# Second attention's rotation: one sine product instead of two, the exchange of halves in the sum, and values copied by ScalarE

## The edit

The table of sines changes its signs and their order, the sine product is one instruction, and GpSimd adds each half from the other half of `prod`. The values are copied from PSUM by ScalarE into one of three buffers (before: by VectorE into `qkr`, and from there by GpSimd into one of two). With it come five smaller changes: the bias products of `qkv` and `lg` become one for both tiles and come first; those of `ao` come first; VectorE's splitting of the biases moves from its beginning to the second step; VectorE reduces `bm4`, `bm5`, `am4` and `am5` ahead of `layernorm_a`; the scratch memory of dynamic DMAs is set to 8192.

```diff
-    sb = np.concatenate([-np.sin(ang), np.sin(ang)], -1)
+    sb = np.concatenate([np.sin(ang), -np.sin(ang)], -1)
...
-        vb = [sb(f"vb{u}", [P, NT, HKV, DB]) for u in range(2)]
+        vb = [sb(f"vb{u}", [P, NT, HKV, DB]) for u in range(3)]
...
             def add_rotary(s, t):
                 for i in range(3):
-                    emptied(pool, s, f"p{t}{i}")
+                    if i == 2:
+                        pool.wait_ge(prod_b, NT * (s + AHEAD["PB"]) + t + 1)
+                    else:
+                        emptied(pool, s, f"p{t}{i}")
                     w = 512 if i < 2 else HKV * DB
-                    part = qkr[:, t, 512 * i:512 * i + w]
-                    nc.gpsimd.tensor_tensor(part, part, prod[:, (3 * t + i) % 2, 0:w], ALU.add).then_inc(add_in, 1)
+                    part, turned = (x.rearrange("p (h a d) -> p h a d", a=2, d=DB // 2) for x in
+                                    (qkr[:, t, 512 * i:512 * i + w], prod[:, (3 * t + i) % 2, 0:w]))
+                    for a in range(2):
+                        ins = nc.gpsimd.tensor_tensor(part[:, :, a], part[:, :, a], turned[:, :, 1 - a], ALU.add)
+                    ins.then_inc(add_in, 1)
...
-                    nc.gpsimd.tensor_copy(vb[u][:, :, :, :].rearrange("p t k d -> p t (k d)"), qkr[:, :, QB:]) \
-                        .then_inc(v_in, 1)
...
+                nc.tensor.matmul(o[:, 0:NT * E].rearrange("p (t e) -> p t e", t=NT), ones3[:, :],
+                                 rb3.unsqueeze(1).broadcast_to([P, NT, E]), start=True, stop=False,
+                                 skip_group_check=True)
                 for t in range(NT):
-                    nc.tensor.matmul(o[:, E * t:E * (t + 1)], tokens_T(s)[:, P * t:P * (t + 1)], rw[:, :],
-                                     start=True, stop=False)
-                    mm = nc.tensor.matmul(o[:, E * t:E * (t + 1)], ones3[:, :], rb3, start=False, stop=True)
+                    mm = nc.tensor.matmul(o[:, E * t:E * (t + 1)], tokens_T(s)[:, P * t:P * (t + 1)], rw[:, :],
+                                          start=False, stop=t == NT - 1, skip_group_check=True)
...
-                    if i == 2:
-                        nc.vector.tensor_copy(qkr[:, t, QB:], ps_r[:, b, w:])
                     nc.vector.tensor_tensor(heads(qkr[:, t, 512 * i:512 * i + w], 0, DB), heads(src, 0, DB),
                                             tab(0, 0, DB), ALU.mult)
-                    nc.vector.tensor_tensor(heads(m2, 0, half), heads(src, half, DB), tab(1, 0, half), ALU.mult)
-                    nc.vector.tensor_tensor(heads(m2, half, DB), heads(src, 0, half), tab(1, half, DB),
-                                            ALU.mult).then_inc(free[b], 1)
+                    nc.vector.tensor_tensor(heads(m2, 0, DB), heads(src, 0, DB), tab(1, 0, DB),
+                                            ALU.mult).then_inc(prod_b if i == 2 else free[b], 1)
...
-                maxima(s, 2, 4)
+                maxima(s, 2, 6)
+                own_maxima_a(s, 4, 6)
                 if "TA" in on:
                     layernorm_a(s)
                 if "PB" in on:
                     normed(n, x1_all[:, NT * n:NT * (n + 1), :])
-                maxima(s, 4, 6)
-                own_maxima_a(s, 4, 7)
+                own_maxima_a(s, 6, 7)
...
+            def take_v(s, t):
+                n, b = s + AHEAD["PB"], RING.bank(s, f"p{t}2")
+                act.wait_ge(prod_b, NT * n + t + 1)
+                nc.scalar.activation(vb[n % 3][:, t, :, :].rearrange("p k d -> p (k d)"), ps_r[:, b, HKV * DB:],
+                                     ACT.Copy).then_inc(free[b], 1)
...
                 neg_max_a(s, 1)
+                if "PB" in on:
+                    take_v(s, 0)
                 take_weights(s, 1)
...
                     take_values_a(s, 0)
                 if "PB" in on:
+                    take_v(s, 1)
                     high_parts(s, 0, 0, 2)
...
-    nc = bacc.Bacc("TRN2", target_bir_lowering=False, num_devices=1)
+    nc = bacc.Bacc("TRN2", target_bir_lowering=False, num_devices=1, dynamic_dma_scratch_size=8192)
```

More of the change, by code:

```diff
@@ L406, in build @@
         add_in = sem("add_in")
-        v_in = sem("v_in")
+        prod_b = sem("prod_b")
         hi_in = sem("hi_in")
@@ L735, in project_out_a @@
             def project_out_a(s):
+                o = [fill(s, f"ao{t}")[:, 0:C] for t in range(NT)]
                 for t in range(NT):
[L738 to L743, removed]
+                    nc.tensor.matmul(o[t], ones3[:, :], bo3, start=True, stop=False)
+                emptied(pe, s, "ot0")
+                emptied(pe, s, "ot1")
+                for t in range(NT):
+                    nc.tensor.matmul(o[t], oTa[:, P * t:P * (t + 1)], woa[:, :], start=False, stop=True) \
+                        .then_inc(full, 1)
             def four_banks(kind):
@@ L819, in project_a @@
                 k = QA + DA
-                for t in range(NT):
-                    nc.tensor.matmul(o[:, k * t:k * (t + 1)], xT_a[:, P * t:P * (t + 1)], wa[:, :],
-                                     start=True, stop=False)
-                    if s == FIRST:
+                if s == FIRST:
+                    for t in range(NT):
+                        nc.tensor.matmul(o[:, k * t:k * (t + 1)], xT_a[:, P * t:P * (t + 1)], wa[:, :],
+                                         start=True, stop=False)
                         mm = nc.tensor.matmul(o[:, k * t:k * (t + 1)], one_row, bias[0:1, 0:k], start=False, stop=True)
-                    else:
-                        mm = nc.tensor.matmul(o[:, k * t:k * (t + 1)], ones3[:, :], ba3, start=False, stop=True)
+                else:
+                    nc.tensor.matmul(o[:, 0:NT * k].rearrange("p (t k) -> p t k", t=NT), ones3[:, :],
+                                     ba3.unsqueeze(1).broadcast_to([P, NT, k]), start=True, stop=False,
+                                     skip_group_check=True)
+                    for t in range(NT):
+                        mm = nc.tensor.matmul(o[:, k * t:k * (t + 1)], xT_a[:, P * t:P * (t + 1)], wa[:, :],
+                                              start=False, stop=t == NT - 1, skip_group_check=True)
                 mm.then_inc(full, 1)
@@ L1003, in values @@
                 o = fill(s, f"bv{i}")
+                if i == 0:
+                    for t in range(NT):
+                        emptied(pe, s - AHEAD["PB"], f"p{t}2")
                 pe.wait_ge(probs_b, s * E_B + (1, 2, NCH - 1, NCH)[i])
@@ L1008, in values @@
                         hk = 2 * pair + b
-                        mm = nc.tensor.matmul(o[DB * b:DB * (b + 1), :], vb[s % 2][:, kt, hk, :],
+                        mm = nc.tensor.matmul(o[DB * b:DB * (b + 1), :], vb[s % 3][:, kt, hk, :],
                                               pt_b(kind)[:, G * hk:G * (hk + 1), :], start=j == 0,
@@ L1110, in routing_step @@
                 maxima(s, 0, 2)
-                pe.wait_ge(v_in, s + 1)
                 values(s, 0)
@@ L1362, in _ @@
             nc.vector.memset(one_row, 1.0).then_inc(bias_in, 1)
[L1363 to L1371, removed]
             dve.wait_ge(prep, 2)
@@ L1491, in rotate @@
                         dve.wait_ge(add_in, at - 1)
-                    if at % 6 == 0 and n:
-                        dve.wait_ge(v_in, n)
                     w, nh = (512, 8) if i < 2 else (HKV * DB, HKV)
-                    half = DB // 2
                     def heads(ap, lo, hi):
@@ L1565, in normed, with split_biases @@
                 ins.then_inc(xn_in, 1)
+            def split_biases():
+                dve.wait_ge(first_bias, 48)
+                dve.wait_ge(late_bias, 32)
+                nc.vector.tensor_copy(bias3[:, :], bias[:, :]).then_inc(bias_in, 1)
+                dve.wait_ge(bias_in, 2)
+                for k, rows in enumerate((slice(RG, 2 * RG), slice(2 * RG, P), slice(2 * RG, P))):
+                    nc.vector.tensor_tensor(bias[rows, :], bias[rows, :], bias3[rows, :], ALU.subtract).then_inc(bias_in, 1)
+                    dve.wait_ge(bias_in, 2 * k + 3)
+                    nc.vector.tensor_copy(bias3[rows, :], bias[rows, :]).then_inc(bias_in, 1)
+                    dve.wait_ge(bias_in, 2 * k + 4)
             def second_step(s):
+                split_biases()
                 maxima_a(s, 0, 12)
```

## The program it belongs to

```
def _neg_half(x):
    x1, x2 = jnp.split(x, 2, axis=-1)
    return jnp.concatenate([-x2, x1], axis=-1)
q = (x @ wq).reshape(b, t, HQ, K)       # HQ = 16, K = 64
k = (x @ wk).reshape(b, t, HKV, K)      # HKV = 4
v = (x @ wv).reshape(b, t, HKV, V)      # V = 64
q = q * cos + _neg_half(q) * sin
k = k * cos + _neg_half(k) * sin
```

## Where the time went without the edit

| | |
|---|---|
| time, median of 3 (lowest to highest) | 522.4 us (520.34 to 522.84) |
| the profiled execution: time, span | 520.61 us, 518.8 us |
| busy: TensorE, VectorE, ScalarE, GpSimd | 86%, 72%, 45%, 32% |
| share of the chain that ended last: TensorE, VectorE, ScalarE | 61%, 20%, 6% |
| cosine product 128x512 and 128x256, mean | 680 ns, 414 ns |
| each half of the sine products, 128x256 and 128x128, mean | 411 ns, 280 ns |
| GpSimd sum 128x512 and 128x256, mean | 1280 ns, 732 ns |
| GpSimd copy of the values, 128x512, mean | 610 ns |
| bias product 128x144 of `qkv` (14 of them), 128x8 of `lg` (16) | 226 ns, 166 ns |

### Profiler output for the unedited kernel

How to read it: one execution, slowest core, us unless ns; L and a number is a source line. 1 busy time by engine, 2 the same in 40 slices (tenths; PEclk the granted TensorE clock), 3 DMA queues, 4 the chain that set the end, 5 groups by cost and what they waited for, 6 DMA issues and landing times.

```text
span 518.8 us, 8905 instructions
## 1 busy us (share of the span) xinstructions
PE 444.8 (86%) x3236; PEld 257.7 (50%) x3236; DVE 371.3 (72%) x1014; ACT 233.0 (45%) x448; POOL 165.0 (32%) x205
## 2 busy tenths in 40 slices
PE   3857676999999999899999999989988979889920
PEld 1423434555455655555564656446444437566620
DVE  3536588967896796888689867948985537665785
ACT  1252623485385257427543852654253330544431
POOL 5113150420243042314122430403413656062541
PEclk9989989899999999999999999999999989899975
DMA  7600000000003002100300030030080162023224
GB/s 204 206 2 1 2 2 2 1 2 2 2 4 81 2 4 52 33 1 4 83 2 4 3 81 2 4 79 6 3 232 15 50 166 88 1 71 110 71 68 96
DMA packets 18905, 23.88 MB, mean 46 GB/s; under 512 B 2438, under 2 KB 15182, under 8 KB 17966
## 3 DMA queue, kind: packets, MB, share of 16 engines
q1 hardware_dynamic: 15116, 18.19, 13.3%
q0 software_dynamic: 1648, 4.07, 2.9%
q10 hardware_dynamic: 2098, 1.05, 0.7%
HBM read 16.71 MB, written 6.28 MB: 44 GB/s over the span
## 4 chain that ended last, share of the span: by engine, by line
PE 61%; DVE 20%; ACT 6%; DMA 5%; issue 5%; POOL 2%; ACTq 1%; POOLq 0%; DVEq 0%
PE ps_r L1009 7%; PE ps_r L1034 6%; PE ps_r L722 5%; PE ps_st L1281 5%; PE ps_st L973 4%; PE ps_r L884 4%; PE ps_r L785 4%; PE ps_r L861 3%; PE ps_r L1022 3%; DMA xs_dram<-x_all,sidx 3%; DVE rmax_a L1379 3%; DVE rmax L1379 2%; PE ps_r L1301 2%; DVE qbuf L1520 2%; PE ps_r L988 2%
## 5 line engine op out<-in xcount | busy, mean ns | idle before, releaser
L614 POOL TENSOR_TENSOR qkr<-qkr,prod 128x512 f32<-128x512 f32 (+1 forms) x48 | 52.5, 1098 | 163.6 <-DVE prod L1508 163.4
L1379 DVE TENSOR_REDUCE rmax_a<-ps_r 128x2 f32<-128x512 f32 (+1 forms) x96 | 62.7, 685 | 42.1 <-PE ps_r L861 42.1
L1379 DVE TENSOR_REDUCE rmax<-ps_r 128x2 f32<-128x512 f32 (+1 forms) x96 | 62.4, 682 | 13.1 <-PE ps_r L988 8.6
L722 PE MATMUL ps_r<-cbt 128*128 128x256 bf16 (+1 forms) x192 | 63.1, 329 | 7.5 <-ACT qbuf L2019 2.8
L1973 ACT ACTIVATE pt<-ps_st 128x1024 f32<-128x1024 f32 x48 | 47.1, 1020 | 29.1 <-PE ps_st L973 29.1
L653 POOL TENSOR_TENSOR oT<-pvb,oT 128x1024 f32<-128x1024 f32 x14 | 33.0, 2381 | 70.5 <-DMA oT<-inv_dram 70.5
L1964 ACT ACTIVATE pt<-ps_st 128x1024 f32<-128x1024 f32 x48 | 46.6, 1024 | 15.7 <-PE ps_st L769 15.5
L2057 ACT ACTIVATE pvb<-ps_r 128x512 f32<-128x512 f32 x32 | 19.0, 596 | 70.4 <-PE ps_r L1009 70.3
L1009 PE MATMUL ps_r<-pt,vb 128*64 128x512 f32 x192 | 49.4, 621 | 0.3 <-ACT pt L1973 0.2
L722 PEld LDWEIGHTS ps_r<-cbt 128*128 128x128 bf16 x192 | 18.8, 98 | 56.3 <-issue 38.7
L861 PE MATMUL ps_r<-kq_a 128*128 128x512 f32 x84 | 42.0, 536 | 0.0
(11 more groups left out here) (251 smaller groups left out, 915.9 us busy)
## 6 DMA issues: line engine op xcount, KB each, us to landing
oT<-inv_dram SPq DMA_DIRECT2D x14, 512.0 KB, 6.3
xs_dram<-pvb SPq DMA_DIRECT2D x1, 2048.0 KB
pt<-in_L_ffn_w SPq DMA_DIRECT2D x2, 1024.0 KB, 7.3
ys_dram<-qkr SPq DMA_DIRECT2D x14, 128.0 KB, 2.0
qkr<-xs_dram POOLq DMA_DIRECT2D x4, 256.0 KB, 4.4
x_all<-in_L_attn_x ACTq DMA_DIRECT2D x1, 896.0 KB, 7.9
pvb<-xs_dram POOLq DMA_DIRECT2D x3, 256.0 KB, 4.3
out<-x_all SPq DMA_DIRECT2D x1, 640.0 KB, 3.8
```

The lines of the kernel that those rows point to most:

```text
L614: nc.gpsimd.tensor_tensor(part, part, prod[:, (3 * t + i) % 2, 0:w], ALU.add).then_inc(add_in, 1)
L722: nc.tensor.matmul(o[:, :, P * (i >= 4):], ident_b, qmask.unsqueeze(1).broadcast_to([P, heads, P]), start=True, stop=False, skip_group_che ...
L1379: nc.vector.tensor_reduce(heads_of(i), ps_r[:, b, :].rearrange("p (h k) -> p h k", h=4 if i < 4 else 2), AX.X, ALU.max).then_inc(free[b], 1)
```

## A guess before measuring

TensorE was taken to bound the long middle steps, VectorE the two filling steps. Gains of 1.5, 1.5 and 2.5 us against losses of 2.5 and 1 us sum to -2 us: 520.4 us, range 516 to 524.5.

## Timing with the edit

Slower: a run takes 1.1% more time than it did.

The changed kernel takes 527.62 us (median of 20 executions, 525.12 to 530.84) beside 521.63 us (median of 20, 518.82 to 526.49) before: a ratio of 1.0106, 95% interval 1.0082 to 1.0131, slower by some 5.5 us. The profiled executions differ a little less: spans of 523.2 and 518.8 us, 4.4 us apart. TensorE's mean granted clock does not set the two kernels apart: it was 0.949 to 0.971 over the executions of the changed kernel, and 0.949 to 0.969 over 19 of the kernel before.

What follows compares the result with a forecast made beforehand.

Steps and rivals of the forecast that it cites:

- Where time is made: Middle steps: TensorE sets the time (busy 45.76 of 46 us); work taken from VectorE counts only where TensorE waits.
- The price of ScalarE's copies: Second value copy ahead of `high_parts` delays the subtractions by 0.55 us a step; two thirds counted in seven steps: +2.5 us.
- its worst case: Whole 0.55 us plus 0.4 us for `p02`'s bank hit TensorE in seven steps, layer norm held up elsewhere: about 526 us.
- The reordered layer norm: Reducing first, while the scores run, removes TensorE's wait in the two steps longer than their neighbours: -2.5 us.
- VectorE's lost instructions in the filling steps: Two filling steps, where VectorE leads: two value copies and six instruction starts fewer, 0.7 us counted in each: -1.5 us.
- GpSimd's doubled sums: GpSimd's sums, about 0.2 us more each, together with the later copy of the softmax sums: +1 us.
- The bias products: One bias product less in `qkv` and `lg` gives TensorE perhaps 0.2 us in each of seven steps: -1.5 us.

## Review

### Why the prediction was wrong

It forecast 520.4 us, within 516 to 524.5; 527.62 was measured.

- **Where time is made: right for the middle steps.** That TensorE sets the time there, and that work taken from VectorE counts only where TensorE waits for a bank, is what the traces show: VectorE lost 13.9 us of work, and the kernel became 1.06% slower.
- **The price of ScalarE's copies: the step that failed, and the main cause.** The prediction saw the chain behind the copy of the second token tile's values (copy, `high_parts`, subtraction, bank), put 0.55 us on it and counted two thirds of that in seven steps, +2.5 us. The first tile's copy, which makes the softmax sums later, was a part of another +1 us; both were counted in full only in its worst case, about 526 us. With the values copied by VectorE and all else as changed, the kernel took 520.84 us, a ratio to the kernel before of 0.9988 against 1.0106: the copies on ScalarE cost some 6 us (4 to 8 by the two intervals). The traces show 3.7 us of it in four middle steps alone (186.69 us, and 183.02 with the values on VectorE). A full step took 46.5 us with both copies on VectorE, 46.8 with only the first on ScalarE, 47.1 with only the second there, 47.5 to 47.6 with both: 0.3 and 0.65 us, in full and in each of these steps, because TensorE's order is fixed and leaves hardly any slack (46.1 of 46.5 us busy). The second chain's delay was sized nearly right: from VectorE's first instruction on its bank to the subtraction it took 1.70 us instead of 1.06. What failed was the share of the two delays that was counted.
- **The reordered layer norm: a gain of 2.5 us forecast, a loss found.** VectorE's 128x4 products there were held up, one for 2.30 us, and reducing the maxima first was to keep that from TensorE. The hold-ups did all but vanish (that product takes at most 0.163 us now, the one ahead of it 1.08 us once), and the step with the 2.30 us became 0.82 us shorter in spite of the copies (48.41 to 47.59). But the pipeline's first steps have no output projection of the second attention behind which to hide the later layer norm: there TensorE waited 4.1 us for the normed tokens instead of 2.8, and 0.9 instead of none. With the old order alone put back the ratio was 1.0043 (1.0010 to 1.0076). I had looked at one step and not at those in which TensorE has less to do. Each undone alone, the copies and this order would together more than make up the 5.5 us; no kernel has both undone, so their sum is not shown.
- **VectorE's lost instructions in the filling steps: -1.5 us forecast, not shown.** From the first query transposes (at 12.84 us before, 13.77 after) to the reduction of the maxima in `bm2` in the second filling step (87.37 and 86.06) the changed kernel gained 2.2 us (72.29 for 74.53 us), but TensorE's granted clock over the last 21 to 23 us of that was 1.00 instead of 0.93, and with the sine product in two instructions again the stretch took 72.14 us. From there to the step's end the changed kernel lost 1.64 us again, in which TensorE's wait for the normed tokens grew by 1.3 us. The sine instruction itself saves little: a 128x512 pair of cosine and sine takes 1.20 us from VectorE as two instructions and 1.26 us as three.
- **GpSimd's doubled sums: +1 us forecast together with the later softmax sums, none of it the sums'.** With the old rotation put back, GpSimd worked 0.77 us less a step and the step took 47.6 us, as with the doubled sums.
- **The bias splitting: not forecast, +0.93 us at the start.** It moved from a place where VectorE waited anyway to one where GpSimd spreads the first queries; GpSimd's copies there took 1.03 and 0.79 us for 0.73 and 0.41. With the splitting put back TensorE's first query transposes started 0.94 us earlier, but the kernel took 528.41 us (median of 4, ratio 1.0138, 1.0069 to 1.0206): that the 0.93 us reach the end is not shown.
- **The bias products: about 0.2 us a step forecast, not told apart.** Steps of 46.5 us with the values on VectorE stand against 46.69 us in the undisturbed step of before, which fits; what else of the change is in this difference is not known.

The Trainium skill, on the page "Perfetto Trace Analysis" (section "Optimizing Scalar/DVE Operations"), says that moving work from VectorE to ScalarE may make sense if VectorE is saturated. This case did not meet the condition: VectorE was busy for 36.95 of the 46.69 us of an undisturbed step, and the move cost time.

### What to carry to other kernels

Work moved to an engine that is busy for less than half of the time can still cost by its place in that engine's order: everything behind it waits for its input too. Here two copies of 0.38 us on ScalarE, 45% busy, cost 0.3 and 0.65 us in each middle step. Before moving work, list what stands behind the new instruction, and which bank or buffer each of these frees for the engine that sets the time. No run put the copies at another place in ScalarE's order, so that a better place would have made them free is not shown. And a reordering is to be read in the filling and draining steps as well, where the work that was to hide it is missing.

### What the runs showed of the hardware that had not been expected

A small VectorE instruction can be held for nearly as long as a GpSimd one runs. In the profiled execution of the changed kernel the 128x80 product that chooses the experts' slots took 2.35 us, starting 0.13 us after GpSimd's 128x1024 products; in that of the kernel before, starting ahead of them, it took 0.24 us. The Trainium skill, "SBUF — State Buffer" (section "Who interferes with whom"), says that a VectorE instruction with two SBUF inputs contends with a GpSimd instruction that reads SBUF, that the shared ports are taken as an exclusive lock, and that the order of issue decides which of the two is blocked. The trace agrees: 2.35 us is nearly the length of one of GpSimd's products (2.38 us on average).

The granted clock of TensorE also moved the end. In the last step sixteen products took 5.35 us after a stretch with 1.66 of 3.9 us busy, at a granted clock of 0.67 on average (1 is 2.4 GHz, one half is 1.2 GHz); with the values on VectorE the same sixteen took 3.65 us at 1.00, after 2.26 of 4.4 us busy. This is 1.7 of the 6.1 us between these two profiled spans. The kernel before had 3.66 us there, and so, to 0.01 us, had the one with the old rotation and both copies on ScalarE; the ones with the old order of the layer norm and with the early bias splitting had 5.35. So, as far as one profiled execution of each kernel shows, this is not tied to the copies.
